# Two sequences of a two-layer decoder interleaved on one core, with the calls of each engine in a new hand-written order

## The chip, the cores and the metric

The kernel runs on 8 cores of one Trainium2 chip. Each core has a TensorE (PE, matmuls; its weight loads are shown as PEld), a VectorE (DVE), a ScalarE (ACT), a GpSimd (POOL) and a SyncE (SP), which here issues the transfers. The cores do not talk to each other: each computes two of the 16 sequences. The metric is the device time in microseconds of the slowest core, from start to end of one launch.

## What is computed

The input is 16 sequences of 128 positions with 256 features, and a context of the same shape. Each of two layers adds an attention-like part, a second one that reads the context, and a feed-forward part to the residual stream x, each behind a layer norm. Cut to what matters:

```python
def _L0_attn_ref(...):   # a gated linear recurrence over the positions
    gate_x = sigmoid(block_diagonal_linear(x, ig_w, ig_b))
    gate_a = sigmoid(block_diagonal_linear(x, ag_w, ag_b))
    ...
    h = a_t * h + x_t                              # lax.scan over 128 positions
def _L0_xattn_ref(...):  # cross attention, 16 heads of 128
    scores = jnp.einsum('bqhd,bkhd->bhqk', q, k)
    attn = jax.nn.softmax(scores, axis=-1)
    ctx = jnp.einsum('bhqk,bkhd->bqhd', attn, v)
    return ctx @ Wo
def _L0_ffn_ref(...):    # gated, in fp8
    outputs = _qdot(gelu(ff_gate) * ff1, w_linear)
def _L1_attn_ref(...):   # retention, 16 heads of 16, ternary weights
    scores = jnp.einsum('bhtd,bhsd,hts->bhts', qi, ki, mask)
    intra = jnp.einsum('bhts,bhsd->bhtd', scores, vi)
```

Behind these come a grouped query attention (16 query heads on 4 key and value heads of 128, rms norms and rotation, keys of x and of the context) and a mixture of 16 experts, four chosen for each position, and one shared:

```python
def _swiglu_ffn(x, wg, wu, wd):
    return jax.nn.silu(x @ wg.T) * (x @ wu.T) @ wd.T
```

## The kernel before

**Tiling.** A core holds x of its two sequences as two tiles of 128 positions x 256 features. In most stages both sequences are worked on together: a projection takes the transposed norm of x, `xT`, with 256 columns (128 positions of each). Nearly every product is done in three f16 matmuls. `split_product` (L70) takes a high and a low f16 part of both operands, made by ACT (`hi`, L220) and DVE (`lo`, L231), and adds high times high, high times low and low times high in PSUM (L72 to L74). This holds for weights, and for activations too: `dve_probs` and `dve_mix` write the low parts of the softmax probabilities and of the attention's mix of values (L497 and L1086 are the helper's lines). The recurrence's gates, the context values of cross attention (L474), the retention's heads and all transposes are f32.

**Stages.** In order of time: the recurrence (`Recurrence`), with keys and values of the context beside it as 16 "jobs" on PE (`cross.pe_job`), cross attention (`Cross`, 8 units of two heads and both sequences), the feed-forward part (`FeedForward`, 4 units), `Retention`, `GroupedQuery` (8 units: four key and value heads for each sequence in turn), and `Experts` (units of two experts of 256 columns each). A norm stands between stages, for both sequences at once: `norm_stats` on DVE, `norm_pow` on POOL, `norm_apply` on DVE, `norm_transpose` on PE, `norm_hi` on ACT and `norm_lo` on DVE.

**Weights.** They come in 52 pieces from memory, 26.97 MB with the inputs, issued by SP into a ring of six slots; a slot comes free when a piece has been split. SP issues them in the order of their numbers.

**Order.** There is no scheduler. The function `engines` writes out for each engine which call comes after which, and every call waits for the semaphores that it needs; an engine does its calls in that order alone. At the seams between stages, `keep_clock` (L238) issues 50 matmuls in all on data that nobody reads, which fill PE while it waits for the norm.

The names in rows are cut at the left in the trace: `ross_then_expert_weights` is `cross_then_expert_weights`, and `ss_keys_values_then_work` is `cross_keys_values_then_work`. Both are regions that hold several things in turn.

## Time and profile before

| | |
|---|---|
| time, median of 3 runs | 299.0 us (298.54 to 307.17) |
| profiled execution, span of the slowest core | 298.2 us (cores 293.4 to 298.2) |
| granted TensorE clock, cores 0 to 3 and 4 to 7 (share of full) | 0.903 and 0.912 |
| busy: PE, DVE, ACT, POOL | 226.8, 205.4, 165.5, 91.3 us |
| instructions in the trace: PE, DVE, ACT, POOL | 1662, 391, 411, 101 |
| moved by DMA | 26.97 MB, mean 90 GB/s |

The span runs from the first to the last instruction of the core. A busy time is the union of an engine's instructions; PE's matmuls overlap in a pipeline, so a row's duration is longer than the pitch between two starts. The granted clock is the share of full speed (2.4 GHz) that TensorE was given; it has two levels, 1.2 and 2.4 GHz, and a stretch's number is the mean of them. In a timeline row, [1.58 <-PE ps L74] means that the engine had been idle for 1.58 us and was released by that PE instruction. A group counts records; an f32 matmul leaves two.

### The profile page before, as it was taken

What the parts mean: (1) busy time and instruction counts of PE and PEld (TensorE: products, weight loads), DVE (VectorE), ACT (ScalarE), POOL (GpSimd) and SP (SyncE); (2) the same over time, 40 slices, a digit from 0 to 9 for tenths busy, and PEclk for the clock granted to TensorE, in tenths of its full rate; (3) what the DMA queues carried; (4) which work ended last, traced back from release to release, by engine and by line L of the source; (5) the groups of instructions that cost most, each with busy time, mean ns of one, the idle gap of its engine ahead of it and who ended that gap; (6) DMA issues with size and microseconds to landing.
All of it is one profiled execution on the core that took longest, in us unless ns stands there. A gap on an engine that the chain in (4) does not pass through costs nothing.

```text
span 298.2 us, 4674 instructions; the slowest of 8 cores (293.4 to 298.2 us)
## 1 busy us (share of the span) xinstructions
PE 226.8 (76%) x1662; PEld 166.7 (56%) x1662; DVE 205.4 (69%) x391; ACT 165.5 (56%) x411; POOL 91.3 (31%) x101
## 2 busy tenths in 40 slices
PE   0897866599984893586996678669987876799992
PEld 0453745487863551366972245356654644588881
DVE  2237966668775699778974547766778744199984
ACT  2499528777765067288220536775777650644430
POOL 2230020121211331930030735691666220033240
PEclk9999979989999699578557979979999979799999
DMA  7946952423365220016562000211111120020001
GB/s 167 317 150 210 280 190 71 134 80 85 128 207 219 73 70 0 1 36 239 166 202 65 0 0 2 54 53 56 53 28 46 50 93 0 0 55 1 2 0 35
DMA packets 8662, 26.97 MB, mean 90 GB/s; under 512 B 1088, under 2 KB 1856, under 8 KB 8512
## 3 DMA queue, kind: packets, MB, share of 16 engines
q1 hardware_dynamic: 8640, 26.68, 28.9%
q8 instruction: 13, 0.21, 0.3%
q14 instruction: 9, 0.07, 0.1%
HBM read 26.42 MB, written 0.26 MB: 89 GB/s over the span
## 4 chain that ended last, share of the span: by engine, by line
PE 38%; DVE 23%; ACT 20%; POOL 8%; issue 7%; DMA 2%; SPq 0%; DVEq 0%; ACTq 0%; POOLq 0%
PE ps L72 10%; PE ps L74 9%; PE ps L73 9%; ACT ss_keys_values_then_work L1326 3%; ACT work L552 3%; DVE ss_keys_values_then_work L1086 3%; PE ps L948 2%; DVE ross_then_expert_weights L231 2%; ACT work L1155 2%; PE ps L474 2%; DMA staging_ring<-in_piece 2%; ACT ross_then_expert_weights L220 2%; ACT ss_keys_values_then_work L1359 2%; DVE gqa_weights L832 2%; DVE gqa_weights L231 2%
## 5 line engine op out<-in xcount | busy, mean ns | idle before, releaser
L231 DVE SCALAR_TENSOR_TENSOR ross_then_expert_weights<-staging_ring,ross_then_expert_weights 128x768 f16<-128x768 f32 (+1 forms) x29 | 34.5, 1191 | 2.0 <-ACT ross_then_expert_weights L220 2.0
L1086 DVE SCALAR_TENSOR_TENSOR ss_keys_values_then_work<-ps,ss_keys_values_then_work 128x512 f16<-128x512 f32 (+1 forms) x32 | 26.0, 819 | 12.5 <-ACT ss_keys_values_then_work L1359 5.2
L72 PE MATMUL ps<-xT_parts,ross_then_expert_weights 128*128 128x256 f16 x100 | 28.4, 284 | 0.4 <-DVE ross_then_expert_weights L231 0.4
L73 PE MATMUL ps<-xT_parts,ross_then_expert_weights 128*128 128x256 f16 x100 | 28.3, 283 | 0.0
L74 PE MATMUL ps<-xT_parts,ross_then_expert_weights 128*128 128x256 f16 x100 | 28.3, 283 | 0.0
L220 ACT ACTIVATE ross_then_expert_weights<-staging_ring 128x768 f16<-128x768 f32 (+1 forms) x29 | 27.1, 938 | 0.0
L1340 POOL TENSOR_TENSOR ss_keys_values_then_work<-ss_keys_values_then_work,work 128x1024 f32<-128x1024 f32 x8 | 15.1, 1893 | 28.3 <-DVE work L1335 28.3
L72 PE MATMUL ps<-ss_keys_values_then_work 128*128 128x256 f16 (+1 forms) x48 | 15.2, 317 | 11.2 <-DVE ss_keys_values_then_work L1086 11.0
L474 PE MATMUL ps<-staging_ring,ctxT_raw 128*128 128x512 f32 x32 | 16.7, 674 | 8.3 <-DMA staging_ring<-in_piece 8.3
L497 DVE SCALAR_TENSOR_TENSOR work<-ps,work 128x512 f16<-128x512 f32 x24 | 16.0, 686 | 8.5 <-ACT work L602 5.4
L1326 ACT ACTIVATE ss_keys_values_then_work<-ps,work 128x256 f32<-128x256 f32 x32 | 18.0, 579 | 6.3 <-DVE work L1315 6.3
L566 POOL TENSOR_TENSOR work<-work,small 128x512 f32<-128x512 f32 x8 | 8.3, 1043 | 42.4 <-DVE small L561 42.4
L1542 POOL TENSOR_TENSOR ss_keys_values_then_work<-ss_keys_values_then_work 128x512 f16<-128x512 f32 (+1 forms) x9 | 9.9, 1100 | 26.9 <-ACT ss_keys_values_then_work L1536 26.9
L1162 DVE TENSOR_TENSOR ross_then_expert_weights<-ps,work 128x512 f32<-128x512 f32 x10 | 6.9, 692 | 13.7 <-ACT work L1155 13.7
L497 DVE SCALAR_TENSOR_TENSOR ss_keys_values_then_work<-ps,ss_keys_values_then_work 128x512 f16<-128x512 f32 x16 | 10.7, 688 | 8.2 <-ACT ss_keys_values_then_work L489 8.2
L231 DVE SCALAR_TENSOR_TENSOR gqa_weights<-staging_ring,gqa_weights 128x1024 f16<-128x1024 f32 x12 | 15.4, 1298 | 0.7 <-ACT gqa_weights L220 0.7
L1570 DVE SCALAR_TENSOR_TENSOR x_residual<-ps,ss_keys_values_then_work,x_residual 128x256 f32<-128x256 f32 x34 | 14.8, 477 | 1.4 <-PE ps L74 0.9
L1382 ACT ACTIVATE ss_keys_values_then_work<-ps 128x512 f16<-128x512 f32 x8 | 4.8, 597 | 19.8 <-PE ps L74 19.8
L74 PE MATMUL ps<-ss_keys_values_then_work 128*128 128x256 f16 (+1 forms) x48 | 15.4, 322 | 0.0
L474 PEld LDWEIGHTS ps<-staging_ring,ctxT_raw 128*128 128x128 f32 x32 | 6.8, 221 | 15.3 <-issue 15.3
L256 POOL TENSOR_TENSOR small<-small,neghalf 128x2 f32<-128x2 f32 x6 | 5.1, 857 | 33.2 <-DVE small L252 33.2
L1155 ACT ACTIVATE work<-ps 128x128 f32<-128x128 f32 x48 | 12.6, 285 | 4.6 <-PE ps L74 4.5
(245 smaller groups left out, 741.1 us busy)
## 6 DMA issues: line engine op xcount, KB each, us to landing
staging_ring<-in_piece SPq DMA_DIRECT2D x34, 512.0 KB, 4.4
staging_ring<-in_piece SPq DMA_DIRECT2D x17, 384.0 KB, 3.4
gqa_weights<-in_ret_weights SPq DMA_DIRECT2D x1, 1024.0 KB, 8.1
x_residual<-in_x SPq DMA_DIRECT2D x2, 128.0 KB, 2.3
ctxT_raw<-in_piece SPq DMA_DIRECT2D x1, 256.0 KB, 4.0
out<-x_residual SPq DMA_DIRECT2D x2, 128.0 KB, 1.8
rows<-in_rows SPq DMA_DIRECT2D x1, 144.0 KB, 12.1
tables<-in_tables SPq DMA_DIRECT2D x1, 144.0 KB, 11.8
```

What stands on the lines that cost most here:

```text
L72: nc.tensor.matmul(out, a[0], b[0], start=start, stop=False, skip_group_check=True)
L73: nc.tensor.matmul(out, a[0], b[1], start=False, stop=False, skip_group_check=True)
L74: return nc.tensor.matmul(out, a[1], b[0], start=False, stop=stop, skip_group_check=True)
L220: self.nc.scalar.activation(self.parts[i][0], self.slot(i), ACT.Copy, scale=WS if i != CTX else 1.0).then_inc(self.s_whi, 1)
L231: self.nc.vector.scalar_tensor_tensor(out=self.parts[i][1], in0=self.slot(i), scalar=WS if i != CTX else 1.0, in1=self.parts[i][0], op0=AL ...
L474: ins = c.nc.tensor.matmul(bank, c.ctx_raw[:, k * T + b * S:k * T + (b + 1) * S], w[:, k, :], start=k == 0, stop=k == KT - 1, skip_group_c ...
L497: self.c.nc.vector.scalar_tensor_tensor(out=out, in0=src, scalar=scale, in1=hi, op0=ALU.mult, op1=ALU.subtract).then_inc(done, 1)
L1086: self.c.nc.vector.scalar_tensor_tensor(out=out, in0=src, scalar=scale, in1=hi, op0=ALU.mult, op1=ALU.subtract).then_inc(done, 1)
L1155: ins = self.c.nc.scalar.activation(self.squares[:, h, :], self.c.bank(bank)[:, h * HD:(h + 1) * HD], ACT.Square, scale=HD ** -0.5 / WS, a ...
L1326: ins = self.c.nc.scalar.activation(self.probs[u % 2][:, h, :], self.c.bank(self.S_BANK + f)[:, j * KEYS:(j + 1) * KEYS], ACT.Exp, scale=s ...
L1340: self.c.nc.gpsimd.tensor_tensor(p, p, self.rinv.unsqueeze(2).to_broadcast([P, REP, KEYS]), ALU.mult).then_inc(self.s_p, 1)
L1570: c.nc.vector.scalar_tensor_tensor(out=c.x[:, b, :], in0=c.bank(self.DOWN + 2 * (u % 2) + j)[:, b * D:(b + 1) * D], scalar=self.combine[:, ...
```

## The change

The same results are computed with the same weights, in another arrangement:

1. **Per sequence.** Norms, `xT`, semaphores, and the units of cross attention, feed-forward, retention and experts are for one sequence each. Matmuls that had 256 columns have 128; twice as many are issued. Cross attention has units of four heads of one sequence; experts have units of four experts x 128 columns.
2. **Order.** The calls of every engine are written out anew: cross attention of sequence 1 lies among the feed-forward and retention of sequence 0, the feed-forward and retention of sequence 1 among the grouped attention of sequence 0, the experts of sequence 0 among the grouped attention of sequence 1, and the experts of sequence 1 are alone at the end. At the start PE does the transposes and gates of the recurrence before the value jobs. SP's order of pieces follows.
3. **One f32 matmul instead of three f16 ones** for probabilities times values and the output projection in both attentions. Probabilities, mixes and values have no low parts, and the pieces `WV`, `WO` and `GO` are used as loaded (`WHOLE`). Half of the cross values are copied by DVE, half by ACT.
4. **keep_clock is gone.**
5. **Small parts.** In the experts silu is a tanh on ACT and one more step on DVE (`dve_silu`), and the route's exponential is ACT's `Exp`: 6 table loads instead of 8. The router runs per sequence. Two scalings per unit of the feed-forward part go from DVE to ACT. The grouped attention adds to the residual in each unit, 8 adds instead of 2.

The constants, `keep_clock` and the norm:

```diff
+VALUES = list(range(WV, WV + 4))
+WHOLE = VALUES + WO + GO
...
-    def keep_clock(self, n, bank):
-
-        words = self.ident[:, :].bitcast(BF16)
-        for _ in range(n):
-            self.nc.tensor.matmul(self.bank(bank)[:, 0:T], words[:, 0:P], words, start=True, stop=True, skip_group_check=True)
...
-    def norm_transpose(self, pe, stage):
-        for b in range(B):
-            pe.wait_ge(self.n_done, B * stage + b + 1)
-            for k in range(KT):
-                ins = self.nc.tensor.transpose(self.bank(0)[:, k * T + b * S:k * T + (b + 1) * S],
-                                               self.xn[:, b, k * P:(k + 1) * P], self.ident[:, :])
-        ins.then_inc(self.n_tp, 1)
...
+    def norm_transpose(self, pe, b, stage, bank):
+        pe.wait_ge(self.n_done[b], stage + 1)
+        for k in range(KT):
+            ins = self.nc.tensor.transpose(self.bank(bank)[:, k * S:(k + 1) * S], self.xn[:, b, k * P:(k + 1) * P], self.ident[:, :])
+        ins.then_inc(self.n_tp[b], 1)
```

Cross attention; the grouped attention is changed in the same way:

```diff
-    def dve_probs(self, dve, u):
-        dve.wait_ge(self.s_phi, u + 1)
-        self.low(self.pT[1], self.c.bank(self.T_BANK), self.pT[0], PSC, self.s_plo)
...
-        pe.wait_ge(self.s_plo, u + 1)
+        b, n = divmod(u, self.PARTS)
+        pe.wait_ge(self.s_pread, u + 1)
+        self.wait_value(pe, b, n)
         if u:
-            pe.wait_ge(self.s_clo, u)
+            pe.wait_ge(self.s_cread, u)
+        else:
+            self.wait_job(pe, 7)
         for i in range(4):
-            j, b = divmod(i, B)
-            at, head = slice(i * S, (i + 1) * S), slice((2 * u + j) * HD, (2 * u + j + 1) * HD)
-            ins = split_product(self.c.nc, self.c.bank(self.C_BANK)[:, at], [p[:, b, head] for p in self.v],
-                                [p[:, at] for p in self.pT], i == 0, True)
+            at, head = slice(i * S, (i + 1) * S), slice((4 * n + i) * HD, (4 * n + i + 1) * HD)
+            ins = self.c.nc.tensor.matmul(self.c.bank(self.C_BANK)[:, at], self.v[b][:, head], self.pT[:, at], start=i == 0,
+                                          stop=True, skip_group_check=True)
         ins.then_inc(self.s_c, 1)
 
...
-    def dve_mix(self, dve, u):
-        dve.wait_ge(self.s_chi, u + 1)
-        self.low(self.mix[1], self.c.bank(self.C_BANK), self.mix[0], 1.0 / PSC, self.s_clo)
...
+        pe.wait_ge(self.s_cread, u + 1)
+        c.wait_loaded(pe, WO[n])
+        if n == 0:
+            pe.wait_ge(c.s_add[1 - b], 1 + b)
+        w = c.parts[WO[n]][0].rearrange("p (a n) -> p a n", a=4)
+        for j in range(4):
+            ins = c.nc.tensor.matmul(c.bank(self.O_BANK)[:, 0:D], self.mix[:, j * S:(j + 1) * S], w[:, j, :],
+                                     start=n == 0 and j == 0, stop=n == self.PARTS - 1 and j == 3, skip_group_check=True)
+        ins.then_inc(self.s_o, 1)
+
```

The experts' silu:

```diff
-    def act_silu(self, act, u):
-        n = len(self.experts(u)) * T
-        act.wait_ge(self.s_gate, u + 1)
-        if u >= 2:
-            act.wait_ge(self.s_t, u - 1)
-        self.c.nc.scalar.activation(self.silu[u % 2][:, 0:n], self.c.bank(self.GATE + u % 2)[:, 0:n], ACT.Silu,
-                                    scale=1.0 / WS).then_inc(self.s_silu, 1)
...
+    def act_tanh(self, act, b, i):
+        n, m = self.UNITS * b + i, self.width(i)
+        act.wait_ge(self.s_gate, n + 1)
+        if n >= 2:
+            act.wait_ge(self.s_t, n - 1)
+        self.c.nc.scalar.activation(self.silu[n % 2][:, 0:m], self.c.bank(self.GATE[b][i % 2])[:, 0:m], ACT.Tanh,
+                                    scale=0.5 / WS).then_inc(self.s_tanh, 1)
+
+    def dve_silu(self, dve, b, i):
+        n, m = self.UNITS * b + i, self.width(i)
+        dve.wait_ge(self.s_tanh, n + 1)
+        self.c.nc.vector.scalar_tensor_tensor(out=self.silu[n % 2][:, 0:m], in0=self.silu[n % 2][:, 0:m], scalar=1.0,
+                                              in1=self.c.bank(self.GATE[b][i % 2])[:, 0:m], op0=ALU.add, op1=ALU.mult).then_inc(self.s_act, 1)
```

The order of PE's calls, at the start and around the seam between cross attention and feed-forward:

```diff
+        rec.pe_transpose(pe)
+        rec.pe_gates(pe)
         cross.pe_job(pe, 0)
...
-        c.keep_clock(12, 5)
-        c.norm_transpose(pe, 2)
-        c.keep_clock(2, 5)
-        for side in range(2):
-            for u in range(ffn.UNITS):
-                ffn.pe_side(pe, u, side)
...
+        cross.pe_transpose(pe, 4)
+        gqa.pe_keys(pe, 0)
+        ffn.pe_x(pe, 0, cross)
+        ffn.pe_side(pe, 0, 0, 0, cross, ret)
+        ffn.pe_side(pe, 0, 0, 1, cross, ret)
+        ffn.pe_side(pe, 0, 1, 0, cross, ret)
+        ffn.pe_side(pe, 0, 1, 1, cross, ret)
+        gqa.pe_job(pe, 1, cross, ffn)
+        cross.pe_mix(pe, 4)
+        cross.pe_transpose(pe, 5)
+        cross.pe_queries(pe, 7)
+        cross.pe_scores(pe, 6)
```

**How the instructions move.** PE at its start, before (L474 is a value job, L268 the norm's transpose, L357 the gates):

```order
L474 MATMUL ps<-staging_ring,ctxT_raw 128x512 x2
L268 MATMUL ps<-ident,x_normed 128x128 x4
L474 MATMUL ps<-staging_ring,ctxT_raw 128x512 x2
L357 MATMUL ps<-work 128x256 x4
L474 MATMUL ps<-staging_ring,ctxT_raw 128x512 x12
```

and after (L520 is a value job, L376 the transpose, L390 the gates, L76 to L78 the three matmuls of a split product, here of the context's keys):

```order
L376 MATMUL ps<-ident,x_normed 128x128 x4
L390 MATMUL ps<-work 128x256 x4
L520 MATMUL ps<-gqa_weights,ctxT_raw 128x512 x8
L76 MATMUL ps<-ctxT_parts,cross_weights_then_experts 128x128
L77 MATMUL ps<-ctxT_parts,cross_weights_then_experts 128x128
L78 MATMUL ps<-ctxT_parts,cross_weights_then_experts 128x128
```

The gates and transposes now stand ahead of all value jobs, and eight value instructions ahead of the keys instead of sixteen.

DVE at the end of the feed-forward part, before (L709 and L712 finish gelu behind its tanh, L716 and L719 are the product and its cast to fp8, L1182 and L1086 belong to the grouped attention's context keys, L740 is the residual add):

```order
L709 TENSOR_SCALAR cross_then_expert_weights<-cross_then_expert_weights 128x512 x2
L712 TENSOR_TENSOR cross_then_expert_weights<-cross_then_expert_weights 128x512 x2
L716 TENSOR_TENSOR cross_then_expert_weights<-cross_then_expert_weights 128x512 x2
L719 TENSOR_SCALAR cross_then_expert_weights<-cross_then_expert_weights 128x512 x2
L1182 TENSOR_TENSOR cross_then_expert_weights<-ps,rows 128x512 x2
L1086 SCALAR_TENSOR_TENSOR cross_keys_values_then_work<-ps,cross_keys_values_then_work 128x512 x2
L740 TENSOR_TENSOR x_residual<-x_residual,cross_keys_values_then_work 128x256 x2
```

and after, in the feed-forward part of sequence 0 (L762 to L772 are the same four steps, L591 is the maximum of scores in cross attention of sequence 1, L493 a low of its queries, L792 the residual add, L277 to L290 the norm):

```order
L762 TENSOR_SCALAR cross_weights_then_experts<-cross_weights_then_experts 128x512
L764 TENSOR_TENSOR cross_weights_then_experts<-cross_weights_then_experts 128x512
L770 TENSOR_TENSOR cross_weights_then_experts<-cross_weights_then_experts 128x512
L772 TENSOR_SCALAR cross_weights_then_experts<-cross_weights_then_experts 128x512
L591 TENSOR_REDUCE small<-ps 128x4
L792 TENSOR_TENSOR x_residual<-x_residual,cross_weights_then_experts 128x256
L277 BN_STATS small<-x_residual 128x6
L279 BN_AGGR small<-small 128x2
L281 TENSOR_SCALAR small<-small 128x1
L493 SCALAR_TENSOR_TENSOR work<-ps,work 128x512
L290 TENSOR_SCALAR x_normed<-x_residual,small 128x256
```

Steps of the other sequence's attention now stand between the feed-forward steps and inside the norm.

DVE in a unit of the grouped attention, before (L1309 and L1315 the maximum of scores, L231 the low of an expert's weights, L1086 lows, L1162 to L1164 the rotation, L1335 a reciprocal):

```order
L1309 TENSOR_REDUCE work<-ps 128x2 x2
L1315 TENSOR_TENSOR work<-work 128x2 x2
L231 SCALAR_TENSOR_TENSOR cross_then_expert_weights<-staging_ring,cross_then_expert_weights 128x768
L1086 SCALAR_TENSOR_TENSOR cross_keys_values_then_work<-ps,cross_keys_values_then_work 128x512
L1162 TENSOR_TENSOR cross_then_expert_weights<-ps,work 128x512
L1163 TENSOR_TENSOR cross_then_expert_weights<-ps,work 128x4x64
L1164 TENSOR_TENSOR cross_then_expert_weights<-ps,work 128x4x64
L1086 SCALAR_TENSOR_TENSOR cross_keys_values_then_work<-ps,cross_keys_values_then_work 128x512
L1335 RECIPROCAL work<-work 128x4
L1086 SCALAR_TENSOR_TENSOR cross_keys_values_then_work<-ps,cross_keys_values_then_work 128x1024
L1086 SCALAR_TENSOR_TENSOR cross_keys_values_then_work<-ps,cross_keys_values_then_work 128x4x128
```

and after, in the grouped attention of sequence 1 (L1593 to L1614 are the router of sequence 0, L1649 the silu step of its first experts, L1413 the next maximum of scores of sequence 1):

```order
L1593 TENSOR_SCALAR retention_then_experts<-retention_then_experts 128x16
L1595 RECIPROCAL retention_then_experts<-retention_then_experts 128x16
L1599 TENSOR_TENSOR retention_then_experts<-retention_then_experts,rows 128x16
L1601 MAX retention_then_experts<-retention_then_experts 128x8
L1603 MEMSET retention_then_experts 128x4
L1605 MATCH_REPLACE retention_then_experts<-retention_then_experts 128x20
L1607 SCALAR_TENSOR_TENSOR retention_then_experts<-retention_then_experts 128x16
L1610 TENSOR_REDUCE retention_then_experts<-retention_then_experts 128x1
L1612 RECIPROCAL retention_then_experts<-retention_then_experts 128x1
L1614 TENSOR_SCALAR retention_then_experts<-retention_then_experts 128x16
L1649 SCALAR_TENSOR_TENSOR gqa_weights<-gqa_weights,ps 128x512
L1413 TENSOR_REDUCE keys_and_tables<-ps 128x2
```

Eleven router and expert steps of sequence 0 now stand ahead of the next maximum of sequence 1's attention, and the lows of 1024 are gone.

## Rows read from the trace of the kernel before

**Rows 1.** The page's first part: span, and busy time of each engine.

```profile
span 298.2 us, 4674 instructions; the slowest of 8 cores (293.4 to 298.2 us)
...
PE 226.8 (76%) x1662; PEld 166.7 (56%) x1662; DVE 205.4 (69%) x391; ACT 165.5 (56%) x411; POOL 91.3 (31%) x101
```

**Rows 2.** Windows, all engines. Columns: stretch, length, PE, PEld, DVE, ACT, POOL busy (count), PEclk, DMA share, GB/s.

```profile
8.30:43.50 35.20, 30.63 (x134) 18.31 (x135) 21.40 (x40) 23.30 (x37) 6.48 (x13) 0.97 0.74 236
68.15:73.08 4.93, 4.57 (x54) 4.04 (x53) 3.89 (x7) 4.12 (x13) 1.04 (x1) 1.00 0.34 110
58.00:98.50 40.50, 33.50 (x350) 28.50 (x351) 28.33 (x46) 27.35 (x82) 7.30 (x7) 0.92 0.44 144
119.00:129.00 10.00, 6.15 (x27) 4.44 (x28) 8.04 (x20) 4.01 (x9) 7.82 (x8) 0.53 0.00 1
129.00:156.00 27.00, 23.27 (x194) 19.89 (x193) 22.50 (x29) 15.34 (x19) 4.29 (x6) 0.69 0.55 170
172.00:251.80 79.80, 62.23 (x421) 43.05 (x421) 52.34 (x100) 48.26 (x154) 38.76 (x35) 0.94 0.14 41
256.50:291.00 34.50, 34.19 (x309) 29.95 (x310) 28.53 (x56) 16.80 (x28) 9.86 (x9) 0.96 0.05 13
```

**Rows 3.** Timeline of PE, cross attention: start, us, instruction, count [idle <-releaser].

```profile
66.54 0.22 PE L72 MATMUL ps<-ss_keys_values_then_work,work 128*128 128x128 f16 x1
...
67.16 0.22 PE L74 MATMUL ps<-ss_keys_values_then_work,work 128*128 128x128 f16 x1
67.21 0.61 PE L573 MATMUL ps<-ident,work 128*128 128x128 f32 x4
67.65 0.27 PE L72 MATMUL ps<-ross_then_expert_weights,work 128*128 128x256 f16 x1
```

**Rows 4.** Timeline of PE, experts, a string of 256 columns.

```profile
261.78 0.27 PE L72 MATMUL ps<-xT_parts,ross_then_expert_weights 128*128 128x256 f16 x1
...
265.93 0.27 PE L74 MATMUL ps<-xT_parts,ross_then_expert_weights 128*128 128x256 f16 x1
```

**Rows 5.** Timeline of PE, first stage, f32.

```profile
14.96 1.89 PE L357 MATMUL ps<-work 128*128 128x256 f32 x8
16.68 10.46 PE L474 MATMUL ps<-staging_ring,ctxT_raw 128*128 128x512 f32 x24
```

**Rows 6.** DVE by line and shape: count | busy us, mean ns | idle before.

```profile
L497 DVE SCALAR_TENSOR_TENSOR work<-ps,work 128x512 f16<-128x512 f32 x24 | 16.0, 686 | 8.5 <-ACT work L602 5.4 <-ACT work L581 1.8 <-ACT work L520 1.3
L231 DVE SCALAR_TENSOR_TENSOR gqa_weights<-staging_ring,gqa_weights 128x1024 f16<-128x1024 f32 x12 | 15.4, 1298 | 0.7 <-ACT gqa_weights L220 0.7
...
L1086 DVE SCALAR_TENSOR_TENSOR ss_keys_values_then_work<-ps,ss_keys_values_then_work 128x1024 f16<-128x1024 f32 x8 | 9.8, 1225 | 5.2 <-ACT ss_keys_values_then_work L1359 5.2
...
L709 DVE TENSOR_SCALAR ross_then_expert_weights<-ross_then_expert_weights 128x512 bf16<-128x512 bf16 x4 | 1.0, 286 | 0.0
```

**Rows 7.** Timeline of DVE and PE, scan to first cross queries.

```profile
25.67 1.27 DVE L408 TENSOR_TENSOR_SCAN work<-work 128x256 f32<-128x256 f32 x2
...
40.71 0.97 PE L268 MATMUL ps<-ident,x_normed 128*128 128x128 f32 x4 [2.25 <-DVE x_normed L261]
...
45.59 0.27 PE L72 MATMUL ps<-xT_parts,ross_then_expert_weights 128*128 128x256 f16 x1
```

**Rows 8.** Timeline, last norm and last adds.

```profile
251.60 0.42 DVE L1406 SCALAR_TENSOR_TENSOR x_residual<-ps,x_residual 128x256 f32<-128x256 f32 x1 [1.58 <-PE ps L74]
...
256.56 0.19 PE L72 MATMUL ps<-small,xT_parts 128*128 128x16 f16 x1 [1.18 <-DVE xT_parts L278]
...
289.82 4.72 DVE L1570 SCALAR_TENSOR_TENSOR x_residual<-ps,ss_keys_values_then_work,x_residual 128x256 f32<-128x256 f32 x10 [0.50 <-PE ps L74]
```

**Rows 9.** Timeline of DVE and POOL, lows of an expert's weights.

```profile
265.95 0.94 DVE L231 SCALAR_TENSOR_TENSOR ross_then_expert_weights<-staging_ring,ross_then_expert_weights 128x768 f16<-128x768 f32 x1
...
270.77 1.16 POOL L1542 TENSOR_TENSOR ss_keys_values_then_work<-ss_keys_values_then_work 128x512 f16<-128x512 f32 x1 [2.77 <-ACT ss_keys_values_then_work L1536]
271.03 1.71 DVE L231 SCALAR_TENSOR_TENSOR ross_then_expert_weights<-staging_ring,ross_then_expert_weights 128x768 f16<-128x768 f32 x1
```

## What I expect, and why

> **What bounds the kernel now.** I read the page's first part, then the work by stretches, then the order of instructions at three seams. The page [rows 1] shows PE busy 76% of the span and DVE 69%, with ACT at 56%: no engine is full. So the question is what each engine waits for. The stretches [rows 2] answer it by stage. In the experts (256.5 to 291.0) PE is busy 34.2 of 34.5 us. In the grouped query attention (172.0 to 251.8) it is busy 62.2 of 79.8, DVE 52.3, ACT 48.3, POOL 38.8: nobody is full, and the four hand work round in a chain. Between stages (119 to 129) the engines take turns, and the granted clock of TensorE is 0.53, in the next 27 us 0.69.
>
> Busy time of a matmul overlaps with its neighbours, so I count issue pitches instead, from undisturbed strings. f16 with 128 columns: 11 pitches in 0.62 us, 0.0564 each; transposes 0.11 (four in 0.44) [rows 3]. f16 with 256 columns: 38 pitches in 4.15 us, 0.109 [rows 4]; with 512 columns twice that, 0.218. f32 with 256 columns: eight records, which are four instructions, from 14.96 to 16.68, 0.43 each; f32 with 512 columns: 24 records, twelve instructions, in 10.46, 0.87, taken as 0.86 [rows 5]. For f32 with 128 columns I take half of 0.43, 0.215.
>
> With these, how dense is PE? A steady unit of cross attention (the stretch of 4.93 us in [rows 2]) issues 24 x 0.109 + 24 x 0.0564 + 4 x 0.11 = 4.41 us in 4.93: **0.89**. The experts: 306 x 0.109 = 33.4 in 34.5: **0.97**. Grouped query attention, by its 421 records (192 of 256 columns, 96 of 512, 32 of 128, 101 transposes and small ones): 54.7 in 79.8, **0.69**.
>
> **The change, PE.** Counted from the two programs and priced by these pitches, before and after: f16 and narrower types, 512 columns 144 to 96 (31.4 to 20.9 us); 256 columns 924 to 222 (100.7 to 24.2); 128 columns 224 to 1048 (12.6 to 59.1); f32, 512 columns 16 to 32 (13.8 to 27.5); f32, 256 columns 8 to 72 (3.4 to 31.0); f32, 128 columns 64 to 96 (13.8 to 20.6); 172 transposes in both, 18.9. The sum goes **from 194.6 to 202.2 us**: the 50 keep_clock matmuls (5.5) go, f32 products of one instruction instead of three f16 ones cost about 11.6 more, narrower columns 1.9. The change does not shorten PE's work. What it can win is the 104 us in which PE now issues nothing.
>
> **The change, the other engines.** DVE loses the lows of the probabilities and of the mixes in cross attention, 16 x 0.686 = 11.0, and four of the eight value lows, 4 x 0.686 = 2.7; the lows of WO and GO, 8 x 1.3 = 10.4; the lows of the probabilities of 1024, 8 x 1.225 = 9.8, and of mix and values in the grouped attention, 12 x 0.683 = 8.2 [rows 6]; and the FFN's two scalings, 8 x 0.286 = 2.3, which ACT takes over. It gains the second silu step (nine of 128x512 at the 0.69 of a low of that size, +6), six more residual adds (6 x 0.42, +2.5), and route, norms and smaller pieces that now come per sequence (+6, an estimate). 205.4 becomes about **176**. ACT goes from 165.5 to about **160**, POOL from 91.3 to about 97 (powers and hidden steps per sequence). So PE is the engine with most work, by 26 us.
>
> **Start.** The first cross queries come at 45.59 [rows 7], 18.6 us after the scan of the recurrence ends (25.67 + 1.27): DVE has weight and value lows in its queue ahead of the residual add, PE its value products. After, PE transposes and gates first and then has 8 value jobs; the scan should end 1.8 us sooner (the gates no longer stand behind two value jobs), at 25.1. Then a weight low 1.2, add 0.4, statistics and power 2.0, apply 0.4, transposes 0.3, hi and lo 0.8, waits between them 1.3: **31.5 us**. By then PE has issued 13.8 us: 8 f32 of 512 columns 6.9, 72 of 128 columns 4.1, gates 1.7, transposes 1.1.
>
> **End.** The last norm before the experts takes 5.0 (251.60 to 256.56 [rows 8]). What is left is the experts of sequence 1: 204 x 0.0564 + 51 x 0.109 = 17.1, at the 0.97 of this stage 17.6. The adds behind the last product: ten take 4.72 now, about six for one sequence 2.7. From the end of the last add (289.82 + 4.72 = 294.54) to the end of the span, 3.7. **29.0 us.**
>
> **Middle.** 202.2 - 13.8 - 19.5 (17.1 and 2.4 of transposes, router and last projection that lie in the end) = 168.9 us to issue. Which density? The trace does not show two sequences interleaved, so I bound it: 0.97 (experts, where independent work always waits) gives 174.1; 0.69 (one sequence's grouped attention by itself, in a chain) gives 244.8. I take 0.90, hardly above the steady cross unit: the order puts experts, feed-forward or retention of one sequence between the links of the other, as the added calls show, yet each engine still runs in a fixed order. **187.7 us.** Sum 31.5 + 187.7 + 29.0 = **248.2 us**, against the span of 298.2; the median lies 0.8 above the span, so 249.
>
> Unknown prices: f32 with 128 columns could cost up to 0.43, which for the 32 new ones is +6.9 (257); for less than 0.215 no row speaks. WO and GO whole: the products wait for the load alone, not for a split. The weights of the first 58 us came at 236 GB/s in the stretch from 8.3 to 43.5 [rows 2], by which the 11.7 MB ahead of the first WO piece need 50 us; its first product stands behind the first four scores, and needs it no earlier. Hidden; if that cover went, some 5 us. Moving the two FFN scalings to ACT costs ACT 5 us, which is free at 0.64 load. The residual adds per grouped unit (0.4 each) lie on DVE beside PE's next unit.
>
> **Rivals.**
> (1) *The chain stays the bound: slower or same.* An engine in fixed order couples both sequences: what is late for one stops the other, as DVE's eleven router and silu steps of sequence 0 ahead of the next score maximum of sequence 1. For it speaks 0.69 in the grouped stretch, where this chain runs; against it that every engine there has a fifth to a half of its time free, and after has the other sequence's work for it. At 0.69 throughout: 31.5 + 244.8 + 29.0 = 305.3, slower. The time of before is met at 168.9 / 237.7 = 0.71. Half-way, 0.79, gives 274.
> (2) *The clock.* keep_clock goes, and PE's holes get the half clock. The granted clock was 0.53 between stages and 0.92 even in the cross loop [rows 2]. At 0.92 on the whole middle: 187.7 / 0.92 = 204.0, so 265. Against it: holes of several us vanish if the other sequence fills them. This fits what the Trainium skill says in "TensorE: Matmul & The Clock Gate", Part 1: half rate is the default and only activity lifts it; by that rule the removal of the dummies is safe only where real work replaces them.
> (3) *DVE and POOL in each other's way.* A low of 768 took 0.94 us by itself and 1.71 beside a POOL tensor_tensor [rows 9]. If all 33 weight splits and lows of that kind met one, DVE's middle would be 176 less 29 at both ends, 147, plus 33 x 0.78 = 26: 173 us. At 0.89 that is 194, and the time 255. It would be a bound by DVE, not far from mine. The Trainium skill, "SBUF — State Buffer", in the part on the engine ports, calls the pair that both share an exclusive lock held for a whole instruction, which the 1.71 agrees with; and it names only operations with two inputs in SBUF (and the fast modes) as affected, so the lows read from PSUM would stay clear.
> (4) *Narrow matmuls cost as much as wide ones*, since each still loads its own 128 x 128 weights: 824 more of 128 columns at 0.109 instead of 0.0564 add 43.3, at 0.90 48, so 296: no change. Against it stand twelve in a row at 0.0564, each with weights of its own [rows 3].
>
> **Numbers.** My case (density 0.84 to 0.97): 0.68. Rival 1: 0.12, of which half-way 0.07, same 0.03, slower 0.02. Rival 2: 0.10. Rival 3 beyond my case: 0.08. Rival 4: 0.02, half of it same. Predicted 249. The range goes down to 232, between the 235 of density 0.97 and the 229 of no hole at all, and up to 270, which takes in rivals 2 and 3 and a density of 0.81. Within 2% is about what a measurement of this kernel can tell from no change: faster 0.94, same 0.04, slower 0.02.
>
> **What would show it.** The scan ends near 25 and the first queries start near 31.5 us. No stretch of the middle has a clock under 0.9. PE's records by pitch come to some 202 us, DVE busy about 176, ACT 160. The last stage from the last residual add of sequence 1's attention to the end takes about 29. If the middle is longer with PE full, a pitch was wrong (f32 first); if it is longer with holes, rival 1, and the idle before PE's rows names the engine; if lows of 768 take 1.7, rival 3.

## The result, and the profile after

The changed kernel takes 240.75 us (median of 4 runs, 240.43 to 240.99), the kernel before beside it 299.0 (298.54 to 300.78). Some runs of any kernel are slower, with the cores of one die at a lower granted clock (one of before took 307.17); times and ratios in this document are of the others. The ratio is 0.804, with a 95% interval of 0.800 to 0.807: 58 us less. The forecast was 249, with a range of 232 to 270.

The first part of the page after (it answers to [rows 1]):

```profile
span 238.8 us, 5395 instructions; the slowest of 8 cores (236.2 to 238.8 us)
...
PE 211.6 (89%) x1960; PEld 165.5 (69%) x1960; DVE 178.5 (75%) x377; ACT 159.2 (67%) x426; POOL 93.6 (39%) x109
```

TensorE has more instructions than before, 1960 records against 1662, and is busy 89% of a shorter span. DVE came down by 27 us to 178.5 (176 was counted).

The windows of the changed kernel, cut at the three places where the prediction cut its sum: the start, the middle from the first cross queries (28.30) to the last residual add of sequence 1's attention, and the end. The columns are those of [rows 2]:

```profile
5.00:28.30 23.30, 19.17 (x131) 12.99 (x131) 15.35 (x31) 16.62 (x25) 3.21 (x7) 1.00 0.97 328
28.30:209.87 181.57, 171.38 (x1539) 133.64 (x1537) 140.41 (x289) 135.14 (x387) 81.12 (x85) 0.99 0.35 102
209.87:238.80 28.93, 21.07 (x296) 18.90 (x294) 21.26 (x53) 6.16 (x14) 6.04 (x7) 0.98 0.03 11
```

Another answer of the same view, every 20 us:

```profile
80.00:100.00 20.00, 20.00 (x190) 17.82 (x190) 15.50 (x27) 13.57 (x42) 7.67 (x11) 1.00 0.58 162
100.00:120.00 20.00, 13.81 (x94) 7.90 (x93) 16.64 (x41) 15.46 (x47) 9.10 (x12) 1.00 0.30 76
120.00:140.00 20.00, 19.17 (x173) 14.78 (x174) 14.87 (x35) 13.23 (x46) 9.13 (x11) 0.91 0.07 21
```

The granted clock is 0.99 over the middle, where [rows 2] had stretches of 0.53 and 0.69. One stretch with holes is left, from 100 to 120, where sequence 1's feed-forward part and the first queries of sequence 0's grouped attention both stand in chains: TensorE is idle for 6.2 of 20 us, DVE busy for 16.6. Behind it, from 120 to 126, the granted clock is 0.72. What TensorE waited for over the whole span, the longest first, before and after:

```profile
PE ps L72 <- DVE ss_keys_values_then_work L1086: 12.9, 10, 2.6
PE ps L474 <- DMA staging_ring<-in_piece: 8.3, 1, 8.3
PE ps L72 <- DVE work L497: 7.4, 8, 1.6
PE ps L268 <- DVE x_normed L261: 5.3, 4, 2.2
PE ps L1209 <- POOL ross_then_expert_weights L1201: 5.2, 3, 2.5
```

```profile
PE ps L376 <- DVE x_normed L290: 6.6, 1, 6.6
PE ps L296 <- DVE x_normed L290: 4.0, 4, 1.9
PE ps L76 <- DVE work L1255: 3.0, 2, 1.8
PE ps L390 <- ACT work L382: 2.1, 1, 2.1
PE ps L1457 <- DVE x_residual L1499: 1.7, 3, 1.4
```

(Columns: waiter, what released it, us in total, times, the longest.) Two rows of before, 12.9 and 7.4 us, are waits for lows in the attentions. After, the longest wait is the one for the first norm, and no low is at the head of the list.

### The profile page after: what moved, and what is told of

The parts are those of the page before. It is cut to its first block, busy times and chain, and to the rows that moved or that the text cites. A ratio compares the mean times of both kernels' runs of the same rounds, so it can differ in the third digit from the quotient of the medians.

```text
span 238.8 us, 5395 instructions; the slowest of 8 cores (236.2 to 238.8 us)
## 1 busy us (share of the span) xinstructions
PE 211.6 (89%) x1960; PEld 165.5 (69%) x1960; DVE 178.5 (75%) x377; ACT 159.2 (67%) x426; POOL 93.6 (39%) x109
## 4 chain that ended last, share of the span: by engine, by line
PE 61%; DVE 11%; issue 11%; POOL 6%; ACT 5%; DMA 2%; SPq 1%; DVEq 0%; POOLq 0%; ACTq 0%
PE ps L76 9%; PE ps L78 9%; PE ps L77 9%; PE ps L660 6%; PE ps L1475 5%; PE ps L1491 4%; PE ps L520 3%; PE ps L1019 3%; PE ps L642 3%; DMA columns<-in_columns 2%; PE ps L1457 2%; PE ps L978 2%; DVE x_residual L1708 1%; POOL oss_keys_values_then_gqa L1442 1%; PE ps L296 1%
## 5 line engine op out<-in xcount | busy, mean ns | idle before, releaser
L76 PE MATMUL ps<-xT_parts,oss_weights_then_experts 128*128 128x128 f16 x184 | 31.7, 219 | 0.0
L78 PE MATMUL ps<-xT_parts,oss_weights_then_experts 128*128 128x128 f16 x184 | 31.7, 219 | 0.0
L77 PE MATMUL ps<-xT_parts,oss_weights_then_experts 128*128 128x128 f16 x184 | 31.7, 219 | 0.0
L268 DVE SCALAR_TENSOR_TENSOR oss_weights_then_experts<-staging_ring,oss_weights_then_experts 128x768 f16<-128x768 f32 (+1 forms) x23 | 23.9, 1055 | 2.7 <-ACT oss_weights_then_experts L257 2.7
L257 ACT ACTIVATE oss_weights_then_experts<-staging_ring 128x768 f16<-128x768 f32 (+1 forms) x23 | 21.0, 931 | 3.0 <-PE ps L660 3.0
L1708 DVE SCALAR_TENSOR_TENSOR x_residual<-ps,retention_then_experts,x_residual 128x256 f32<-128x256 f32 x34 | 16.4, 483 | 7.0 <-PE ps L78 5.6
L1442 POOL TENSOR_TENSOR oss_keys_values_then_gqa<-oss_keys_values_then_gqa,keys_and_tables 128x1024 f32<-128x1024 f32 x8 | 16.4, 2048 | 12.4 <-DVE keys_and_tables L1437 12.4
L1428 ACT ACTIVATE oss_keys_values_then_gqa<-ps,keys_and_tables 128x256 f32<-128x256 f32 x32 | 17.8, 574 | 2.8 <-DVE keys_and_tables L1417 2.5
L613 POOL TENSOR_TENSOR work<-work,small 128x512 f32<-128x512 f32 x8 | 10.0, 1256 | 23.9 <-DVE small L608 23.9
L76 PEld LDWEIGHTS ps<-xT_parts,oss_weights_then_experts 128*128 128x128 f16 x184 | 18.0, 98 | 1.0 <-DVE work L493 0.6
L77 PEld LDWEIGHTS ps<-xT_parts,oss_weights_then_experts 128*128 128x128 f16 x184 | 18.0, 98 | 0.8 <-issue 0.5
L78 PEld LDWEIGHTS ps<-xT_parts,oss_weights_then_experts 128*128 128x128 f16 x184 | 18.0, 98 | 0.0
L520 PE MATMUL ps<-gqa_weights,ctxT_raw 128*128 128x512 f32 x32 | 15.9, 637 | 0.0
L660 PE MATMUL ps<-oss_weights_then_experts,work 128*128 128x256 f32 x64 | 15.7, 388 | 0.0
L1491 PE MATMUL ps<-gqa_weights,oss_keys_values_then_gqa 128*128 128x256 f32 x64 | 15.4, 384 | 0.0
L1491 PEld LDWEIGHTS ps<-gqa_weights,oss_keys_values_then_gqa 128*128 128x128 f32 x64 | 11.5, 190 | 1.9 <-ACT oss_keys_values_then_gqa L1483 0.6
L660 PEld LDWEIGHTS ps<-oss_weights_then_experts,work 128*128 128x128 f32 x64 | 11.5, 190 | 1.7 <-ACT work L650 0.2
```

The source lines that it names most:

```text
L76: nc.tensor.matmul(out, a[0], b[0], start=start, stop=False, skip_group_check=True)
L77: nc.tensor.matmul(out, a[0], b[1], start=False, stop=False, skip_group_check=True)
L78: return nc.tensor.matmul(out, a[1], b[0], start=False, stop=stop, skip_group_check=True)
L257: self.nc.scalar.activation(self.parts[i][0], self.slot(i), ACT.Copy, scale=WS if i != CTX else 1.0).then_inc(self.s_whi, 1)
L268: self.nc.vector.scalar_tensor_tensor(out=self.parts[i][1], in0=self.slot(i), scalar=WS if i != CTX else 1.0, in1=self.parts[i][0], op0=AL ...
L520: ins = c.nc.tensor.matmul(bank, c.ctx_raw[:, k * T + b * S:k * T + (b + 1) * S], w[:, k, :], start=k == 0, stop=k == KT - 1, skip_group_c ...
```

## Does the order or the structure make the gain?

Theory A says that the gain comes from the order: the other sequence's work fills the holes of a chain. Theory B says that it comes from the structure: fewer lows, whole weights, units of one sequence. Four kernels keep every instruction of the changed kernel and move calls back behind the stage that they were mixed into, on all four engines. The edit of the first, on TensorE (on the others alike):

```diff
-        moe.pe_x(pe, 0, gqa)
...
-        moe.pe_route(pe, 0, gqa)
-        moe.pe_gate_up(pe, 0, 0)
...
         gqa.pe_project(pe, 7)
+        moe.pe_x(pe, 0, gqa)
+        moe.pe_route(pe, 0, gqa)
+        moe.pe_gate_up(pe, 0, 0)
```

> The changed kernel with one border put back: the expert products of sequence 0 (projections, silu, product, high and low part, residual adds, router) are called behind the last call of the grouped attention of sequence 1 on each engine; the same instructions otherwise. Theory A (the gain is that the other sequence's work fills TensorE where an attention chain leaves it idle): about 14 us of expert products that lie in holes of sequence 1's attention now come behind it, so 8 to 14 us more than the 240.7 of the changed kernel, 249 to 255, and the grouped attention of sequence 1 alone shows about 0.7 to 0.8 of PE busy. Theory B (the gain is in the structure: fewer low parts, whole weights, per-sequence units; the order matters little): within 2 us of 240.7.

Measured: 260.96 us (260.79 to 261.11).

The second moves the calls of `ffn` and `ret` for sequence 0, with their norms, behind `cross.pe_project(pe, 7)` and its like on the others:

```diff
-        ffn.pe_side(pe, 0, 0, 0, cross, ret)
...
         cross.pe_project(pe, 7)
+        ffn.pe_side(pe, 0, 0, 0, cross, ret)
```

> The changed kernel with another border put back: feed-forward and retention of sequence 0 (and the context keys of grouped attention that wait for them) are called behind the last call of cross attention of sequence 1 on each engine. Theory A: their chain of norm, gelu and retention steps has little PE work, about 13 us, and runs alone for some 25 us, so 12 to 20 us more, 253 to 261, with a stretch behind cross attention in which PE is busy less than 0.6. Theory B: within 3 us of 240.7.

Measured: 269.05 us (268.57 to 269.3).

The third moves the units of the grouped attention behind sequence 1's retention:

```diff
-        gqa.pe_queries(pe, 0, ffn)
...
         ret.pe_out(pe, 1)
+        gqa.pe_queries(pe, 0, ffn)
```

> The changed kernel with the third border put back: the units of the grouped attention (queries, scores, softmax, mix, projection) are called behind the last call of sequence 1's retention on each engine. Theory A: feed-forward and retention of sequence 1 run alone, 12 to 20 us more, 253 to 261. Theory B: within 3 us of 240.7.

Measured: 270.99 us (270.48 to 273.07).

The fourth has all three edits.

> All three borders put back together: stage after stage for both sequences, with every other part of the change in place. Theory A: the three costs add up, 35 to 50 us, 275 to 290, so nearly all of the gain of 59 us is gone. Theory B: under 250, the structure keeps the gain.

Measured: 319.61 us (318.51 to 320.44). The kernel before on that same chip had cores 4 to 7, or two of them, at a lower granted clock in all of its seven runs (305.7 to 311.0 us for the slowest core), so cores 0 to 3 are compared: the slowest of them took 297.7 us in the kernel before and 316.6 in this one (medians).

So theory B falls, and A holds with sizes of its own. The changed kernel was not run on this chip; it took 240.8 to 245.9 on those where it ran. The kernel before has a granted clock of 0.90 to 0.91 on cores 0 to 3 here, as on the chip of the 240.8, and 0.89 to 0.90 on that of the 245.9, so 240.8 is the likelier mark. Against it the four cost 20, 28, 30 and 79 us; against 245.9 they cost 15, 23, 25 and 74. The sum of the three single ones is 79, or 63, so the costs add up within what the chip leaves open. All four are above what was expected. And the whole structure of the change in stage order is 6% **slower** than the kernel before (316.6 / 297.7). The structure as a whole doesn't pay by itself; it is what makes the order possible. (Its parts, one f32 matmul instead of three f16 ones above all, were not run one by one. The calls within a stage stand as they stood in the mixture, one sequence's behind the other's. A better order within the stages might give a part of these 19 us back; that wasn't tried.)

Where the time goes shows in the page of that kernel:

```profile
span 316.8 us, 5395 instructions; the slowest of 8 cores (312.0 to 316.8 us)
...
PE 242.0 (76%) x1960; PEld 181.6 (57%) x1960; DVE 183.7 (58%) x377; ACT 161.2 (51%) x426; POOL 93.0 (29%) x109
```

and in its windows:

```profile
85.00:165.00 80.00, 50.41 (x374) 38.45 (x373) 36.92 (x77) 33.90 (x75) 9.98 (x14) 0.77 0.15 47
165.00:262.00 97.00, 77.04 (x383) 48.41 (x383) 55.70 (x111) 53.91 (x181) 43.31 (x44) 0.87 0.14 37
```

The span is 78.0 us longer than after. TensorE's idle time went from 27.2 (238.8 - 211.6) to 74.8 us, 47.6 more; the other 30.4 are busy time: the same matmuls took 242.0 instead of 211.6 us. A hole is paid twice, once as idle time and once because the granted clock falls in it (0.77 and 0.87 here, 0.99 after) and the work behind it runs slower. I had priced the holes alone. The pages of the single experiments say the same, each against after, which ran on another chip: late_experts has 13.0 us more idle time and 6.9 more busy time, late_ffn 18.7 and 9.6, late_attention 20.2 and 9.9. The idle time alone is what was expected for the whole (8 to 14, 12 to 20, 12 to 20 and 35 to 50 us; late_attention is 0.2 above its range); the busy time came on top. The hole of the second, and that of the third:

```profile
100.00:120.00 20.00, 10.12 (x72) 7.11 (x70) 8.53 (x21) 9.09 (x24) 1.77 (x3) 0.81 0.00 0
120.00:140.00 20.00, 17.61 (x120) 12.74 (x120) 11.24 (x29) 10.02 (x30) 3.31 (x6) 0.68 0.07 22
```

```profile
120.00:140.00 20.00, 13.56 (x108) 11.68 (x109) 6.01 (x11) 4.52 (x9) 0.59 (x2) 0.59 0.07 20
140.00:160.00 20.00, 11.07 (x45) 5.14 (x43) 7.15 (x17) 5.97 (x32) 6.35 (x10) 0.73 0.01 1
```

No engine is full in the second fence: DVE is busy 6 and 7 of 20 us. This is one sequence's chain by itself.

## What bounds the changed kernel?

The mark for these, the changed kernel itself on the same chip:

> The changed kernel unchanged, as the mark for the others of this chip. Both theories: about 241 us.

Measured: 241.0 us (240.4 to 241.56); ratio to before 0.801 (0.798 to 0.804), before 300.87. The three that follow are on this chip, and are set against it by their ratios.

TensorE's work in a place off the chain:

```diff
+        for again in range(2):
             for j in range(4):
                 for k in range(KT):
                     ins = split_product(c.nc, bank[:, j * S:(j + 1) * S], [p[:, k, j * HD:(j + 1) * HD] for p in w],
```

> The changed kernel with every query projection of cross attention issued twice (the second overwrites the first with the same values): 8 x 24 matmuls of 128 columns, 10.8 us of TensorE work at the pitch of 0.0564, in the first 100 us, made a unit or more ahead of the attention that reads it. Theory A (with the holes filled, TensorE is the bound there): 9 to 11 us more. Rival C (DVE and the chain through it still set the pace, TensorE has room): 0 to 4 us more.

Measured: 250.74 us, ratio 0.834 (0.832 to 0.836). (0.8343 - 0.8012) x 300.87 = 10.0 us more for 10.8 us of work. With the cross attention filled, TensorE's work is paid nearly in full, and each of these 192 matmuls of 128 columns costs what its pitch says: nothing here shows a dearer narrow matmul.

DVE's work, beside the grouped attention:

```diff
+        if i >= MOE:
+            self.nc.vector.scalar_tensor_tensor(out=self.parts[i][1], in0=self.slot(i), scalar=WS, in1=self.parts[i][0],
+                                                op0=ALU.mult, op1=ALU.subtract).then_inc(self.s_first, 1)
+            dve.wait_ge(self.s_first, i - MOE + 1)
```

> The changed kernel with the low part of each of the 17 expert weights written twice by DVE: 17 x 0.95, 16 us of DVE work more, nearly all of it beside the grouped attention, where DVE is busy about 0.75. Theory A: DVE has a quarter of its time free, but its fixed order puts each extra low ahead of a link of a chain, so a part shows, 4 to 9 us more. Rival C (DVE is the bound there): 14 to 17 us more. No effect at all, under 2 us, would mean that DVE's time in this stretch is free.

Measured: 257.35 us (256.48 to 257.45), ratio 0.855 (0.852 to 0.858), which is (0.8547 - 0.8012) x 300.87 = 16.1 us more. A quarter to a half of the 16 us was expected to show; the loss is as large as the added work was reckoned, as rival C has it. DVE's busy time grew by more than that, from 178.8 to 197.6 us on core 4. Its windows there, beside the same stretches of the changed kernel (core 2):

```profile
120.00:160.00 40.00, 35.33 (x268) 25.16 (x267) 33.19 (x68) 26.14 (x95) 22.22 (x23) 0.96 0.13 41
160.00:213.00 53.00, 44.38 (x363) 35.14 (x361) 46.01 (x82) 30.80 (x83) 23.71 (x22) 0.87 0.15 46
```

```profile
120.00:160.00 40.00, 39.12 (x287) 27.91 (x288) 30.58 (x67) 29.05 (x107) 22.20 (x27) 0.96 0.16 50
160.00:213.00 53.00, 49.89 (x443) 39.70 (x441) 39.10 (x85) 30.99 (x79) 22.45 (x19) 1.00 0.12 38
```

DVE is not full even now (46.0 of 53), yet TensorE loses 5.5 us there and its clock goes to 0.87. The extra lows stand in DVE's row ahead of steps that TensorE needs. TensorE's waits for a residual add (L1504 there) came to 4.5 us against 1.7 after, those for a silu step (L1654) to 4.3 against none. Two of the second lows also met POOL's multiplication of the probabilities (L1447) and took 2.53 us instead of 0.96:

```profile
165.14 2.52 POOL L1447 TENSOR_TENSOR oss_keys_values_then_gqa<-oss_keys_values_then_gqa,keys_and_tables 128x1024 f32<-128x1024 f32 x1 [1.98 <-DVE keys_and_tables L1442]
...
165.94 2.53 DVE L273 SCALAR_TENSOR_TENSOR oss_weights_then_experts<-staging_ring,oss_weights_then_experts 128x768 f16<-128x768 f32 x1
```

So DVE's quarter of free time in the changed kernel is not free for more work in these places. Both engines pace the grouped stretch: TensorE by its load, DVE by its row.

The start:

```diff
+        cross.pe_job(pe, 0)
+        cross.pe_job(pe, 1)
         rec.pe_transpose(pe)
         rec.pe_gates(pe)
-        cross.pe_job(pe, 0)
-        cross.pe_job(pe, 1)
```

> The changed kernel with the first two context value jobs of TensorE put ahead of the transposes and gates of the recurrence again (four f32 matmuls of 512 columns, 3.4 us). Theory A (the recurrence, then the norm, sets the start, and the start passes on to the end in full): the scan ends 1 to 3 us later and the whole takes 1 to 3 us more. Rival D (the start hides behind the value and key jobs): under 0.7 us.

Measured: 253.45 us, ratio 0.842 (0.839 to 0.845), 12.3 us more. Direction as in theory A, the size missed by far. The timelines tell why. The first is of this kernel, TensorE's first instructions and DVE's scan; the second the changed kernel's:

```profile
12.36 6.86 PE L520 MATMUL ps<-gqa_weights,ctxT_raw 128*128 128x512 f32 x8 [12.36 <-DMA gqa_weights<-in_piece]
...
32.58 1.27 DVE L440 TENSOR_TENSOR_SCAN work<-work 128x256 f32<-128x256 f32 x2
```

```profile
6.55 1.09 PE L376 MATMUL ps<-ident,x_normed 128*128 128x128 f32 x4 [6.55 <-DVE x_normed L290]
9.77 3.78 PE L390 MATMUL ps<-work 128*128 128x256 f32 x8 [2.13 <-ACT work L382]
...
21.95 1.27 DVE L440 TENSOR_TENSOR_SCAN work<-work 128x256 f32<-128x256 f32 x2
```

The value job waits for its piece until 12.36, since SP now loads two key pieces ahead of it, and the gates stand behind that wait and behind the two jobs, which take 6.7 us here (12.36 to 19.06, four instructions with a pitch of 1.68 instead of 0.86). The scan comes 10.6 us later, and the end 12.3. The other 1.7 us are in part clock: TensorE stood idle for 2.7 us before 28.50, and the next 11.5 us ran at 0.55:

```profile
28.50:40.00 11.50, 8.68 (x84) 8.34 (x85) 8.48 (x17) 5.12 (x8) 0.55 (x1) 0.55 0.99 229
```

Two things follow: the order of TensorE and that of SP belong together, and this delay at the start was passed on to the end in full.

## Smaller parts, and two tries at something faster

On a third chip, with a mark of its own:

> The changed kernel unchanged, as the mark for the others of this chip. Both theories: about 241 us.

Measured: 245.89 us, ratio 0.813 (0.809 to 0.817); before 302.53.

The change's part 4 alone, in the kernel before:

```diff
-        for _ in range(n):
+        for _ in range(0):
```

> The kernel before with its 50 keep_clock matmuls taken out and nothing else (the change's part 4 alone). Theory A (the dummies stand in holes where TensorE waits anyway, and hold the granted clock up where real work is missing): 2 to 6 us slower than before, with a lower granted clock behind the seams. Rival E (they only take 5.5 us of TensorE): up to 3 us faster.

Measured: 302.47 us (302.02 to 303.12), ratio 1.001 (0.999 to 1.003). Neither theory has the time. Theory A has the clock right at the first seam: between 98 and 119 it is 0.72 without the dummies and 0.89 with them. Further on it is much as it was. The windows without the dummies, and the first stretch of the kernel before:

```profile
98.00:119.00 21.00, 15.15 (x76) 8.73 (x74) 18.48 (x45) 10.62 (x30) 6.49 (x5) 0.72 0.15 51
119.00:129.00 10.00, 5.29 (x21) 3.17 (x20) 8.31 (x21) 4.57 (x12) 7.82 (x8) 0.54 0.00 1
129.00:156.00 27.00, 22.83 (x184) 19.46 (x184) 22.93 (x30) 15.15 (x19) 4.22 (x6) 0.66 0.56 175
```

```profile
98.00:119.00 21.00, 14.88 (x89) 9.02 (x86) 18.75 (x46) 10.80 (x32) 6.76 (x5) 0.89 0.15 50
```

The other two stretches stand at 0.53 and 0.69 in [rows 2]. The two profiles are of different chips, but on the chip of the runs the mean granted clock of the eight cores fell as well, from 0.891 with the dummies to 0.874 without. So the dummies held the clock up, and it was worth no time on the whole: removing keep_clock gave nothing and cost nothing. Whether the lower clock and the 5.5 us of dummies cancel, or neither counted, isn't shown.

A swap of two neighbours on DVE:

```diff
-        gqa.dve_key(dve, 4)
         gqa.dve_rotate(dve, 0)
+        gqa.dve_key(dve, 4)
```

> The changed kernel with two neighbouring calls of DVE swapped: the rotation of the first query unit of the grouped attention ahead of the rotation of sequence 0's own keys, since TensorE stands 1.8 us at 112.2 for the former. Theory A: 0.5 to 1.2 us faster than the changed kernel. Rival: the keys are then as late as the queries were, no change (within 0.3 us) or up to 1 us slower.

Measured: 246.98 us, ratio 0.819 (0.816 to 0.821) beside 0.813 (0.809 to 0.817) of the mark: some 1 us slower by the medians, with intervals that touch, so unclear; not faster, in any case. The wait for the rotation went from 3.0 to 1.6 us, as meant, and another took its place. TensorE's waits in this kernel:

```profile
PE ps L1298 <- POOL keys_and_tables L1291: 2.2, 1, 2.2
...
PE ps L76 <- DVE work L1255: 1.6, 1, 1.6
```

L1298 transposes the keys, which POOL had finished in time before: the mark has no wait there.

The columns first on SP's queue:

```diff
+        c.load_columns(sp)
         rec.load(sp, 0)
         rec.load(sp, 1)
         c.load_piece(sp, CTX)
-        c.load_columns(sp)
```

> The changed kernel with the small transfer of per-feature columns issued by SP ahead of the two transfers of x instead of behind them and the context. ScalarE stands 5.2 us for it at the start (until 7.29) with the copy of the gates' input queued behind. Theory A (the start passes on to the end one to one): the gates and the scan come 0.8 to 1.4 us earlier, and so does the end. Rival F: x is later by its 0.45 us of issuing, or the weight splits between gates and scan take the time up, and nothing changes (within 0.4 us) or it is slower.

Measured: 240.94 us (240.66 to 243.11), ratio 0.805 (0.802 to 0.809) beside 0.804 and 0.801 of the changed kernel: no change. The columns landed at 2.89 instead of 7.29, but the second tile of x came later, by far more than SP's issue:

```profile
8.04 1.09 PE L376 MATMUL ps<-ident,x_normed 128*128 128x128 f32 x4 [8.04 <-DVE x_normed L290]
9.86 3.78 PE L390 MATMUL ps<-work 128*128 128x256 f32 x8 [0.73 <-ACT work L382]
```

The transposes moved from 6.55 to 8.04 (on all eight cores they start between 7.65 and 8.17, and between 6.02 and 7.04 in the changed kernel) and the gates stayed where they were (9.77 to 9.86): rival F, with a delay of x three times the one it named. Whether earlier gates would have helped was therefore not tested. None of the versions beats the changed kernel.

## Why the prediction was right, point by point

- **PE's work goes up, not down.** The 202.2 us rest on pitches of before. After, four f32 matmuls of 128 columns run from 50.64 to 51.54, 0.225 each (0.215 taken); four of 256 columns from 207.84 to 209.67, 0.457 (0.43 taken); two of 512 columns from 47.09 to 48.86, 0.885 (0.86 taken). The upper bound of 0.43 for 128 columns is out. By these the three f32 kinds cost 1.0, 1.9 and 0.8 us more than the sum had, 3.7 in all.

```profile
50.64 1.06 PE L642 MATMUL ps<-work,oss_keys_values_then_gqa 128*128 128x128 f32 x8
...
207.84 1.99 PE L1491 MATMUL ps<-gqa_weights,oss_keys_values_then_gqa 128*128 128x256 f32 x8
```

- **The other engines.** DVE 178.5 (176 forecast), ACT 159.2 (160), POOL 93.6 (97).
- **Start, 31.5 forecast, 28.30 measured.** This term was mis-sized by 3.2 us. The scan ends at 23.2 instead of 25.1: the gates have nothing ahead of them at all, neither a job nor its transfer, and start at 9.77 instead of 14.96. It could have ended sooner still, as the four gates took 3.57 us (9.77 to 13.34), twice the 1.72 of [rows 5]. In values_first they stand behind the value jobs and take 1.83 (20.39 to 22.22), and there the value jobs are the slow ones; the granted clock of both stretches reads 1.00, so why TensorE's first work goes at half pace isn't shown. And of the chain behind the scan 5.1 us passed to the queries, not 6.4.
- **Middle, 187.7 forecast, 181.6 measured.** 168.9 / 181.57 = 0.93, or 0.95 with the 3.7 us by which f32 was priced too low (172.6 / 181.57). One job of keys more than counted was done before 28.30 (96 matmuls of 128 columns, not 72; 1.4 us), which takes 0.01 off both. The density of 0.90 "hardly above the steady cross unit" was the term that was too careful; the truth lies between that unit and the experts' 0.97. The stretch from 80 to 100 has TensorE busy without a gap.
- **End, 29.0 forecast, 28.9 measured** (209.87 to 238.80).
- Sum of the misses: 3.2 + 6.1 + 0.1 = 9.4, and 248.2 - 9.4 = 238.8, the span.
- **Rival 1**, the chain as the bound, is much what the kernel is without the order: stage_order has 0.76 of PE busy. Its price was too low in one respect: the prediction took holes without the clock that falls in them.
- **Rival 2**, the clock, did not come for the middle as a whole, for the reason given: there are few holes left (0.99). But "no stretch under 0.9" was too strong, as the 0.72 from 120 to 126 shows. Its premise that keep_clock held the clock up is borne out between 98 and 119 (0.72 without, 0.89 with), and yet worth no time, as before_no_keep shows. The Trainium skill, "TensorE: Matmul & The Clock Gate", Part 1, has activity release the clock; both this and stage_order, with 0.77 and 0.87 where its holes are, agree.
- **Rival 3.** The lows of 768 became quicker, 968 ns in the mean against 1157 before. So the price of 1.71 was not met; the longest took 1.27 us. On POOL's side the multiplication of the probabilities (L613 here) went the other way, from 1043 to 1256 ns. The two engines still meet, but then it is POOL that takes longer: with a low from 159.67 (0.93 us) its multiplication L1442, begun at 159.83, took 2.52 us, and 1.89 by itself (at 175.38). With doubled lows DVE was the one that waited (2.53, above). The rows of DVE by shape, of before and then of after, and POOL's of after:

```profile
L231 DVE SCALAR_TENSOR_TENSOR ross_then_expert_weights<-staging_ring,ross_then_expert_weights 128x768 f16<-128x768 f32 x17 | 19.7, 1157 | 0.0
```

```profile
L268 DVE SCALAR_TENSOR_TENSOR oss_weights_then_experts<-staging_ring,oss_weights_then_experts 128x768 f16<-128x768 f32 x15 | 14.2, 968 | 0.0
```

```profile
L1442 POOL TENSOR_TENSOR oss_keys_values_then_gqa<-oss_keys_values_then_gqa,keys_and_tables 128x1024 f32<-128x1024 f32 x8 | 16.4, 2048 | 12.4 <-DVE keys_and_tables L1437 12.4
...
L613 POOL TENSOR_TENSOR work<-work,small 128x512 f32<-128x512 f32 x8 | 10.0, 1256 | 23.9 <-DVE small L608 23.9
```

  POOL is busy 39% of the span, and TensorE waited for it 1.0 us in all. But the prediction's sentence that PE "is the engine with most work, by 26 us" hid something: work on DVE in the grouped stretch counts nearly one for one too (expert_lows_twice, 16.1 us of time for 18.8 of DVE's).
- **Rival 4**, narrow matmuls as dear as wide ones, is out by queries_twice: 10.0 us for 192, 0.052 each, not 0.109.

## What to carry to other kernels

A kernel whose stages are chains through several engines may not become faster by less work on one of them (here 22 us less on DVE in stage order won nothing): look for a second, independent chain (here the other sequence), and put its work between the links, on every engine's queue and on the one that loads. Estimate such a change by the work of the fullest engine over a density, start and end counted apart, and take the density nearer to the densest stretch with enough independent work (0.97 here; 0.94 came out) than to the chain. Once the holes are filled, free time on a second engine need not be room: in the grouped stretch DVE's row was as tight as TensorE's load, and the one swap of neighbours that was tried only moved the wait.

## What I had not expected

- The structure alone, in stage order, is slower than the kernel before (316.6 against 297.7 us on cores 0 to 3 of one chip), though it has 22 us less work on DVE (183.7 against 205.4).
- A hole of TensorE costs more than its length (78.0 us of span for 47.6 us of idle time, across two chips), by the clock behind it.
- The 50 dummy matmuls lifted the clock at one seam (0.89 against 0.72) and made no difference in time (1.001, 0.999 to 1.003).
- Two matmul jobs put ahead of the gates cost 12.3 us and not 1 to 3, by a transfer that they wait for, by the 6.7 us that they take there, and by the clock behind; and a transfer of 38 KB ahead of x made x 1.5 us later, though it takes SP only 0.43 us to issue.
